# The residual addition of the last two units of an inverse transform, moved from VectorE to an identity product on TensorE

**Profile.** How to read it: one execution, slowest core, us unless ns; L and a number is a source line. 1 busy time by engine, 2 the same in 40 slices (tenths; PEclk the granted TensorE clock), 3 DMA queues, 4 the chain that set the end, 5 groups by cost and what they waited for, 6 DMA issues and landing times.

```text
span 161.1 us, 2865 instructions
## 1 busy us (share of the span) xinstructions
PE 149.8 (93%) x1096; PEld 109.6 (68%) x1096; DVE 119.9 (74%) x263; ACT 90.9 (56%) x135; POOL 50.5 (31%) x64
## 2 busy tenths in 40 slices
PE   7899999999979999989799996899999999999990
PEld 5799458695768577979666674344444588888970
DVE  0104878745899978963369999869998969999961
ACT  3246326642015002392635659979999949999410
POOL 8000400006794000000002538089999910000002
PEclk9999999999999999999999999999999999999999
DMA  5999999200000000000000000000000000003307
GB/s 159 271 291 401 418 414 418 107 4 0 0 0 4 0 4 0 2 0 0 4 0 2 0 0 0 4 0 0 2 0 4 0 0 0 4 0 130 131 6 258
DMA packets 4253, 12.23 MB, mean 76 GB/s; under 512 B 608, under 2 KB 1120, under 8 KB 3728
## 3 DMA queue, kind: packets, MB, share of 16 engines
q1 hardware_dynamic: 3808, 11.85, 20.4%
q10 hardware_dynamic: 432, 0.20, 0.5%
HBM read 9.95 MB, written 2.10 MB: 75 GB/s over the span
## 4 chain that ended last, share of the span: by engine, by line
PE 73%; DVE 14%; DMA 4%; ACT 3%; issue 2%; POOLq 1%; POOL 1%; SPq 0%; DVEq 0%; ACTq 0%
PE ps L1260 17%; PE ps L1227 9%; PE ps L1028 9%; PE ps L1221 6%; PE ps L1172 5%; PE ps L1040 5%; DMA arena<-ctx_in_dram 4%; PE ps L994 4%; PE ps L1049 3%; PE ps L1186 3%; PE ps L1089 3%; DVE sm L873 2%; DVE sm L857 2%; ACT arena L548 2%; PE ps L1181 2%
## 5 line engine op out<-in xcount | busy, mean ns | idle before, releaser
L1260 PE MATMUL ps<-woutq,arena 128*128 128x256 f16 x256 | 28.3, 273 | 0.0
L1260 PEld LDWEIGHTS ps<-woutq,arena 128*128 128x128 f16 x256 | 25.1, 98 | 3.1
L611 ACT ACTIVATE arena<-ps,colv,sm 128x1024 f32<-128x1024 f32 (+1 forms) x19 | 19.2, 1080 | 1.4 <-PE ps L1227 1.2
L950 DVE SCALAR_TENSOR_TENSOR arena<-scr,sm,arena 128x1024 f16<-128x1024 int16 x16 | 19.6, 1280 | 0.4 <-ACT scr L645 0.4
L1227 PE MATMUL ps<-arena,winq 128*128 128x512 f16 x64 | 18.2, 380 | 0.3 <-DVE arena L909 0.3
L1221 PE MATMUL ps<-arena,winq 128*128 128x512 f16 x64 | 18.2, 379 | 0.0
L637 ACT ACTIVATE scr<-arena,sm 128x1024 int16<-128x1024 f32 x15 | 16.0, 1136 | 0.0
L1049 PE MATMUL ps<-wvo,arena 128*128 128x256 f32 x64 | 15.9, 389 | 0.0
L925 DVE TENSOR_REDUCE sm<-arena 128x1 f32<-128x1024 f32 x13 | 14.9, 1208 | 0.6 <-ACT arena L611 0.6
L1028 PE MATMUL ps<-arena,wqk 128*128 128x512 f32 x32 | 14.3, 595 | 0.0
L1049 PEld LDWEIGHTS ps<-wvo,arena 128*128 128x128 f32 x64 | 11.5, 190 | 2.8 <-issue 1.6
(11 more groups left out here) (197 smaller groups left out, 273.0 us busy)
## 6 DMA issues: line engine op xcount, KB each, us to landing
arena<-x_dram SPq DMA_DIRECT2D x4, 512.0 KB, 10.7
out_dram<-arena SPq DMA_DIRECT2D x7, 256.0 KB, 2.0
arena<-ctx_in_dram SPq DMA_DIRECT2D x3, 448.0 KB, 7.7
tabs<-tabr_dram SPq DMA_DIRECT2D x1, 1328.5 KB, 16.2
arena<-winT_dram SPq DMA_DIRECT2D x1, 1024.0 KB, 18.2
arena<-wout_dram SPq DMA_DIRECT2D x1, 1024.0 KB, 19.6
arena<-turn_dram SPq DMA_DIRECT2D x1, 1024.0 KB, 20.3
arena<-ctx_in_dram SPq DMA_DIRECT2D x2, 224.0 KB, 3.3
```

Of the source, the lines that this page charges most:

```text
L611: a.activation(H[:, f, t0:t0 + 512 * count], ps[:, b0:b0 + count, :].rearrange("p n c -> p (n c)"), ACT.Gelu, bias=colv[:, 6 + f:7 + f], s ...
L950: v.scalar_tensor_tensor(out=low_piece(n), in0=n16[:, n % 8, :], scalar=rf[:, f:f + 1], in1=piece(Hhi, n), op0=ALU.mult, op1=ALU.subtract) ...
L1260: last = t.matmul(o[:, 256 * (k % 2):256 * (k % 2) + 256], part[:, f, t0:t0 + 128] if part is Hhi else part[:, f % 4, t0:t0 + 128], woutq[ ...
```

**Timings so far.**

- median of 3 runs: 162.74 us (162.01 to 163.16)
- profiled execution: time, span: 162.86 us, 161.1 us
- TensorE busy: 149.8 us (93%)
- VectorE busy: 119.9 us (74%)
- ScalarE busy: 90.9 us (56%)
- GpSimd busy: 50.5 us (31%)
- granted TensorE clock: 1.0 over the whole span

**Task.**

```python
def _layernorm(x, axis=-1, eps=1e-05):
    m = jnp.mean(x, axis=axis, keepdims=True)
    v = jnp.var(x, axis=axis, keepdims=True)
    return (x - m) / jnp.sqrt(v + eps)
...
    x = x + _L0_xattn_ref(_layernorm(x, axis=-1), ctx_1024, ctx_1024, L0_xattn_Wq, L0_xattn_bq, L0_xattn_Wk, L0_xattn_bk, L0_xattn_Wv, L0_xattn_bv, L0_xattn_Wo, L0_xattn_bo)
    x = x + _L0_ffn_ref(_layernorm(x, axis=-1), L0_ffn_W_in, L0_ffn_b_in, L0_ffn_W_out, L0_ffn_b_out)
    return x
```

**Modification.** For units 6 and 7 TensorE first multiplies the identity table by x (f32, 128 x 512) into the PSUM bank and then accumulates the inverse's product on it. VectorE takes the statistics of these units straight from PSUM and adds nothing. ScalarE copies the two sums into `xs` after the second square root (`deviation(1)`) and before the copies of `TY` 2 and 3. The second normalisation on either engine waits for both copies. A later user of the bank of units 6 and 7 waits for the copy of ScalarE.

```diff
@@ -259,7 +259,7 @@
             "EQ": lambda i: [(S["pre_ready"], 1)],
             "OO": lambda i: [(S["os_a" if i % 2 == 0 else "os_d"], i // 2 + 1)],
             "TR": lambda i: [(S["tr_a"], i + 1)],
-            "IV": lambda i: [iv_emptied(i)],
+            "IV": lambda i: iv_emptied(i),
             "TY": lambda i: [(S["yt_ready"], i + 1)],
             "AM": lambda i: [(S["yq_scale"], 1)],
             "M1": lambda i: [(S["h_ready"], i // 2 + 1 if i < 2 * PAIRS else i + 1 - PAIRS)],
@@ -268,13 +268,17 @@
         }
 
         POOL_SUMS = (4,)
+        PE_SUMS = (6, 7)
 
         def added(i):
             by_pool = sum(k <= i for k in POOL_SUMS)
             return (S["x2_p"], by_pool) if i in POOL_SUMS else (S["x2_ready"], i + 1 - by_pool)
 
         def iv_emptied(i):
-            return (S["iv_a"], sum(k <= i for k in POOL_SUMS)) if i in POOL_SUMS else added(i)
+            if i in PE_SUMS:
+                k = sum(j <= i for j in PE_SUMS)
+                return [(S["x2_a"], k)]
+            return [(S["iv_a"], sum(k <= i for k in POOL_SUMS)) if i in POOL_SUMS else added(i)]
 
         Y_BLOCKS = {"y_a": (0, 1, 4, 5, 8, 9, 12, 13), "y_p": (2, 3, 6, 7, 10, 11, 14, 15)}
 
@@ -410,6 +414,8 @@
                 g.tensor_tensor(xs[:, 512 * i:512 * i + 512], scr[:, n, 0:512], xs[:, 512 * i:512 * i + 512], ALU.add).then_inc(S["x2_p"], 1)
             def normalise(n):
                 pool.wait_ge(S["rs_ready"], n + 3)
+                if n:
+                    pool.wait_ge(S["x2_a"], 2)
                 for b in Y_BLOCKS["y_p"]:
                     if b // 8 == n:
                         g.tensor_scalar(y3[:, b, :], x3[:, b, :], rs[:, b:b + 1], nmr[:, b:b + 1], ALU.mult, ALU.add).then_inc(S["y_p"], 1)
@@ -563,6 +569,8 @@
 
             def normalise(n):
                 act.wait_ge(S["rs_ready"], n + 3)
+                if n:
+                    act.wait_ge(S["x2_a"], 2)
                 for b in Y_BLOCKS["y_a"]:
                     if b // 8 == n:
                         a.activation(y3[:, b, :], x3[:, b, :], ACT.Identity, bias=nmr[:, b:b + 1], scale=rs[:, b:b + 1]).then_inc(S["y_a"], 1)
@@ -582,12 +590,18 @@
             for i in range(6):
                 turned(i)
             taken(0)
+            def summed(i):
+                act.wait_ge(S["iv_stats"], PE_SUMS.index(i) + 1)
+                a.copy(xs[:, 512 * i:512 * i + 512], bank("IV", i)).then_inc(S["x2_a"], 1)
+
             turned(6)
             turned(7)
             deviation(0)
             normalise(0)
             transposed(0, 1)
             deviation(1)
+            summed(6)
+            summed(7)
             transposed(2, 3)
             normalise(1)
             transposed(4, 5, 6, 7)
@@ -881,10 +895,12 @@
             statistics(5)
             roots(0)
             statistics(4)
-            for i in (6, 7):
-                residual(i)
-                last = statistics(i)
-            link(last)
+            for i in PE_SUMS:
+                filled(dve, "IV", i)
+                v.bn_stats(st[:, 2 * i, :], bank("IV", i)[:, 0:256])
+                last = v.bn_stats(st[:, 2 * i + 1, :], bank("IV", i)[:, 256:512])
+                last.then_inc(S["iv_stats"], 1)
+            dve.wait_ge(S["iv_stats"], 2)
             spreads(1)
             largest(0)
             roots(1)
@@ -1182,8 +1198,11 @@
                 done(last)
 
             def inverse(i):
+                o = take_bank(pe, "IV", i)
+                if i in PE_SUMS:
+                    t.matmul(o, tb("I"), xs[:, 512 * i:512 * i + 512], start=True, stop=False)
                 pe.wait_ge(S["tr_a"], i + 1)
-                done(t.matmul(take_bank(pe, "IV", i), tb("FT"), ct[:, 512 * i:512 * i + 512], start=True, stop=True))
+                done(t.matmul(o, tb("FT"), ct[:, 512 * i:512 * i + 512], start=(i not in PE_SUMS), stop=True))
 
             attend(0, 1, 2, 3)
             vproj(15)
```

More of the change, by code:

```diff
@@ L210, in build @@
                  "mean_ready shift_ready wide_zero cand_ready v16_ready ex_ready eq_ready zr_ready rz_ready pre_ready wn_ready "
-                 "vh_ready mix_a mix_d os_a os_d tr_a x2_ready sd_ready "
+                 "vh_ready mix_a mix_d os_a os_d tr_a x2_ready x2_a iv_stats sd_ready "
                  "var_ready rs_ready y_a y_d yt_ready am_ready sc1_ready winq_ready "
```

**Predicted.** The prediction took VectorE to bound the kernel where the change acts, with its gain lost in ScalarE's queue behind TensorE's later transposes; 162.74 us plus about 0.95 gave 163.7 us, range 162.6 to 164.7.

**Effect.** Change in run time: +0.42%.

The changed kernel took 163.14 us (median of 20 executions), the kernel before 162.69 us in as many. The ratio is 1.0042, with a 95% interval of 1.0025 to 1.0059, which is 0.41 to 0.96 us more (0.68 us by the ratio itself; the two medians lie 0.45 us apart). The time lies inside the predicted range, and the change made the kernel slightly slower.

A forecast was written before the change was run, and what follows sets the result against it.

The forecast's parts named there:

- VectorE's gain: Units 6 and 7 on VectorE: two additions of 0.67 us removed, variances finished about 1.2 us earlier, lost in ScalarE's queue.
- The sum: Whole kernel: 162.74 us before plus about 0.95 us gives 163.7 us.
- the delay of ScalarE's second normalisation: ScalarE's half of the second normalisation starts about 97.75 us instead of 96.71, 1.0 us later.
- the first pair of copies: ScalarE's copies of the first two transposes move from 92.80 to about 94.5 us and end near 95.6.
- the two later pairs: On ScalarE after the second root: two new copies, some 1.0 us, then the next two transposes' copies, 1.0 us.
- VectorE's last two searches: VectorE's searches for the largest value wait for ScalarE's blocks of the second normalisation and end about 0.9 us later.
- The way to the other side: ScalarE's idle 0.81 and 0.76 us before root and normalisation absorb the shift; the variances' 1.2 us carries through: 161.5 us.

**Why the prediction was right, and what it missed.**

The changed kernel is 0.42% slower (interval 0.25 to 0.59%, about 0.7 us). The main cause: the two f32 identity products occupy TensorE for 1.7 us in front of the ones products and the transposes of the normalised array, so ScalarE's copies of the first transposes, and GpSimd's conversion behind them, began 1.63 us later. ScalarE's second square root stands in the queue behind these copies, and VectorE's gain is lost there; what is queued behind the root on ScalarE, and what the late conversion holds up on VectorE, then add the rest. "The stretch" below is the time from the first product of unit 6 to the group of low products of the feed-forward layer that waits for the scaled values: 15.64 us before the change, 16.32 us after. With 16 of the 18 ones products taken away, so that the transposes came back to their old place, it fell to 14.59 us, with the identity products and the new copies still in place.

The forecast was right in its sign and in the mechanism that it named, which was not the whole of it. Its range, 162.6 to 164.7 us, is wide beside the effect: no change at all would have lain in it.

- VectorE's gain. The prediction said that the variances would be ready about 1.2 us earlier. They were, by 1.17 us. It said that this gain would be lost because ScalarE's square root stands in the queue behind the copies of the first transposes. That is what the trace has: the variances' step starts at 93.09, the root at 95.65, and VectorE is idle for 1.16 us ahead of its reciprocal, which starts 7.34 us behind unit 6's start, against 7.27 before the change. With root and new copies put ahead of those copies, and nothing else changed, the stretch was 15.83 us, so this order accounts for 0.49 of the 0.68 us.
- The sum. 0.95 us was predicted, 0.68 us measured in the stretch. The term that was too large is the delay of ScalarE's second normalisation, said to be 1.0 us; taken from the start of unit 6 it was 0.78 us. The largest part of the difference is in the first pair of copies: the prediction let it take 1.1 us, close to its recorded 1.07, and the two later pairs 1.0 us each. But the records of neighbouring instructions overlap: from start to start a pair takes 0.95 us (95.85 to 96.80). The Trainium skill's page "ScalarE: Activation LUTs" says, in its section "What ACT_TABLE_LOAD costs", that back-to-back activations overlap by about 93 ns. The trace agrees roughly: a copy of 128x512 has a record of 0.59 us, and a pair has a step of 0.95 us, so the overlap is about 0.11 us. The prediction also had it wrong whom VectorE's last two searches waited for. The prediction says ScalarE's blocks, but the row of the kernel before that it points to has GpSimd as what ended the wait; only after the change was it ScalarE. GpSimd's blocks had come a little later than ScalarE's, so the searches moved by 0.68 us and not by 0.78.
- The chain that was missed. The prediction let ScalarE's queue alone carry the delay and gave GpSimd no part in it. A second chain was almost as long. GpSimd's conversion of the first high piece of y waits for the same transposes; delayed, it ran from 95.85 to 96.89, across VectorE's root computation, and one step there took 0.68 us instead of 0.17. With TensorE's identity products alone, no new copy on ScalarE and VectorE still adding x, the stretch was 16.23 us: 0.59 of the 0.68 us were there already, and 0.51 of these were that held step. The cost seen is thus no sum of TensorE's and ScalarE's shares. From the changed kernel's 16.32 us the stretch fell by 0.09 us with the new copies cut to 8 columns, not at all with GpSimd's conversion cut from 1024 to 64 columns (16.33 us), and by 0.60 us with both cut (15.72 us).
- The way to the other side. It was held possible that ScalarE's idle time ahead of the root and the normalisation (0.81 and 0.76 us) absorbs the shift, for 161.5 us. Both gaps did close, but the 1.63 us by which the copies came later and the 0.95 us of new copies are more than they could hold. ScalarE got a new gap of 1.77 us ahead of the late transposes, and in the queue's order nothing could use it; with root and new copies put ahead, it was used.

The held step is a matter of two engines and one memory. The Trainium skill's page "SBUF — State Buffer" says, in its section "SBUF: two separate sides", that VectorE and GpSimd share one pair of SBUF ports under an exclusive lock: of a VectorE instruction with two SBUF inputs and a GpSimd instruction that reads SBUF, the one that starts first has the pair to its end, and "the other fully blocks". The traces agree: the step, a scalar_tensor_tensor with two tensors in SBUF, ended with GpSimd's instruction in the changed kernel and in the two with the identity products alone and with narrow copies (0.68 us each), and took 0.17 us when that instruction was cut short. A reciprocal of one input, which began during GpSimd's instruction, was over in 0.20 us.

Left open: whole times scatter more than the stretch. With 2 ones products the trace has the stretch 1.05 us under before, while the ratio's interval reaches only to 0.7 us under; with GpSimd's conversion narrow the time was 1.4 us over before with 0.69 us of it in the stretch. In the profiled executions more than half of the difference lies in the first 14 us, while the input arrives: they are over 0.25 and 0.33 us later in these two than in the kernel before. The executions that weren't profiled have no trace, so for them it stays open. Each stretch is read from one trace.

**What to carry to other kernels.**

Work taken from the bounding engine is gained only if nothing that it frees stands in another engine's queue behind work that became later; so follow what the engine that takes the work does next, filler products included, and shorten these or put the freed instruction ahead. Follow GpSimd's queue as well: an instruction of it that slides onto VectorE's two-input steps holds them until it ends. Where two chains are about equally long, cutting either one alone shows next to nothing, and only the cut of both tells that each is a cause.

**What the runs showed of the hardware that was not expected.**

- An 8-column step of VectorE with two SBUF inputs took 0.68 us under a GpSimd instruction and 0.17 us without it; the reciprocal (0.20 us) wasn't held.
- Statistics of 128x256 straight from PSUM took 0.41 to 0.43 us, the same as from SBUF (two in 0.75 us).
- With 2 instead of 18 ones products in this place the granted TensorE clock was still 1.0 over the whole span of the profiled execution, so these 16 products weren't needed to keep it there.
